# Window attention with a residual on one Trainium2 core: the residual adds go to ScalarE and GpSimd, the fill and the last stores are put in a new order

## The chip, the cores and the metric

The kernel runs on one core of a Trainium2 chip. A core has five engines that run side by side: TensorE (PE in the profile; PEld is its weight load), VectorE (DVE), ScalarE (ACT), GpSimd (POOL) and SyncE (SP), whose queue here starts nearly all transfers. They wait for each other by semaphores. The metric is the device time of one execution in microseconds (us). The shares and timelines come from one profiled execution.

## The reference

The input x is 32 images of 16 x 16 tokens with 96 channels, in float32. It is normalised per image in 32 groups of 3 channels, goes through attention in windows of 16 tokens with 3 heads of 32 and a relative position bias, and is added to the result:

```python
qkv = gn(x) @ Wqkv + bqkv                      # windows (32, 16) of 16 tokens
q, k, v = split(qkv, 3)                        # 3 heads of 32 each
attn = softmax(q * 32**-0.5 @ k.T + bias)      # 16 x 16 per window and head
y = x + (attn @ v) @ Wm + bm
```

## The kernel before

The 8192 tokens are worked through in 16 chunks of 512 tokens (two images), numbered c = 0 to 15; `LAST` is 15. Each engine has an order of work that is written out by hand: a fill for the first chunks, a loop, and an end. Every chunk goes through the same stages, spread over several periods of the loop, so that in one period the engines work on some five chunks.

- SyncE loads x into one of 8 slots (`load`), and TensorE transposes it (`transpose_x`, L778).
- VectorE takes per-channel statistics (`channel_stats`: two `bn_stats` of L593, then the squares of L596 and the sums of L597 and L599). TensorE averages them over groups (`group_stats_product`, L789, into the last columns of the bank `ps_y`), and VectorE reads that out (`group_means`, L607).
- GpSimd makes the scale and the shift of the normalisation of it (`variances` L334 to L339, `inverse_root` L347, `mean_shift` L353); ScalarE applies them (`normalised_x`, L428).
- TensorE makes K's second head (`k_second_head`, L800), K's first head with Q (`q_product`, L819) and K's third head with V (`v_product`, L829). ScalarE copies the second head (`copy_k1`, L442), the first head and Q (`copy_k0_q`, L450 and L451) and V (`copy_v`, L471). The third head is transposed by VectorE (`k_last_head`, L585) and copied half by ScalarE (`copy_k2`, L460), half by GpSimd (`copy_k2`, L368). SyncE spreads V over a block-diagonal layout by four transfers (`spread_v`).
- TensorE makes the scores (`scores`, L850) from Q and a block-diagonal K that holds the bias too. VectorE takes the row maxima (`row_maxima`, L614) and subtracts them (`less_max`, L623); ScalarE takes the exponentials (`exponentials`, L495); VectorE transposes them (`transpose_exp`, L634).
- TensorE multiplies them with V and a column of ones (`exp_v`, L869); VectorE takes reciprocals (L640), normalises (`normalise`, L650) and transposes the result (`transpose_o`, L657); TensorE multiplies it with Wm (`output_product`, L881).
- VectorE adds x to the result, straight out of `ps_y` (`residual`, L684), and SyncE stores it (`store`) from one of two buffers of `y_out`. For chunks 13 and 14 ScalarE copies the result out of PSUM (`copy_y`, L488) and GpSimd adds (`residual_end`, L386). The last chunk is done in two halves of 64 rows (`output_half` L891, `residual_half` L693, `store_half` L239), the second of them in two banks.

In the loop, TensorE's order is: transpose of x(c), output product (c-4), scores (c-2), K's second head (c-1), exp_v (c-3), group statistics product (c), Q (c-1), V (c-1). VectorE's is: K's last head (c-2), statistics (c), residual (c-4), row maxima and subtraction (c-2), reciprocals (c-3), group means (c), normalisation (c-3), transposed exponentials (c-2), transposed output (c-3). ScalarE's is: K's third head (c-1), normalised x(c), V (c-1), exponentials (c-1), K's second head (c), K's first head and Q (c). GpSimd's is: normalisation (c), K's third head (c-1).

Two waits of TensorE matter here. The scores of chunk c wait for both halves of the third head's copy, and the group statistics product waits until the bank that it shares with the output product has been read:

```python
pe.wait_ge(k2_act, n(c))            # scores(c)
pe.wait_ge(k2_pool, n(c))
pe.wait_ge(y_ready, n(c - 4))       # group_stats_product(c)
```

Of the kernel before, what the change touches and what calls it, by code (L numbers as in the profile page):

```python
# [34 lines left out]
P = 128  # L35
# [7 lines left out]
def build_preact_window_attention(nc, x, w_qkv, b_qkv, w_m, b_m, rel_table, out):  # L43
# [23 lines left out]
    with ExitStack() as ctx:  # L67
# [44 lines left out]
        y_sum = sb("y_sum", [P, 2, NB * C])  # L112

# [16 lines left out]
        y_half = (y_ps[1], ps_s)  # L130
# [54 lines left out]
        ON_POOL = (LAST - 2, LAST - 1)  # L185
# [11 lines left out]
        def columns(half):  # L197

            if half == 0:
                return [(0, NB * C)]  # L200
            return [(0, NB * C // 2), (NB * C // 2, NB * C)]
# [20 lines left out]
        def _(sp):  # L222
            def load(c):
                slot = c % X_SLOTS
                if c >= X_SLOTS:
                    sp.wait_ge(y_ready, n(c - X_SLOTS))
                sp.dma_start(x_in[:, slot, :], x_dram[c]).then_inc(x_loaded[slot], 16)

            def store(c):
                if c in ON_POOL:  # L230
                    sp.wait_ge(y_pool, ON_POOL.index(c) + 1)
                else:
                    sp.wait_ge(y_ready, n(c))
                sp.dma_start(out_dram[c], y_out[:, c % 2, :]).then_inc(y_stored[c % 2], 16)

            def store_half(half):
                rows = slice(half * P // 2, (half + 1) * P // 2)
                sp.wait_ge(y_ready, LAST - len(ON_POOL) + 1 + 2 * half)
                sp.dma_start(out_dram[LAST][rows, :], y_out[rows, LAST % 2, :]).then_inc(y_stored[LAST % 2], 16)  # L239
# [62 lines left out]
        def _(pool):  # L302
# [79 lines left out]
            def residual_end(c):  # L382
                par = c % 2
                pool.wait_ge(y_stored[par], uses(c - 2, 2))
                pool.wait_ge(y_copied, ON_POOL.index(c) + 1)
                nc.gpsimd.tensor_tensor(y_out[:, par, :], y_sum[:, par, :], x_in[:, c % X_SLOTS, :], ALU.add).then_inc(y_pool, 1)  # L386

# [5 lines left out]
            for c in range(1, CHUNKS):  # L393
# [8 lines left out]
            for c in ON_POOL:  # L402
                residual_end(c)

        @block.scalar
        def _(act):
# [78 lines left out]
            def copy_y(c):  # L485

                act.wait_ge(y_done, n(c))
# [32 lines left out]
            exponentials(1)  # L520
            copy_v(2)
# [5 lines left out]
            for c in range(4, CHUNKS):  # L527
# [13 lines left out]
            for c in ON_POOL:  # L541
                copy_y(c)

        @block.vector
        def _(dve):
# [108 lines left out]
            def transpose_part(c, part, b0, b1):  # L654

                dve.wait_ge(o_normed, n(c) + part)
                nc.vector.transpose(by_pair(o_t[0:C, c % 2, :])[:, b0 * PPB:b1 * PPB],  # L657
# [20 lines left out]
            def residual(c):  # L678
                par = c % 2

                if c >= 2:
                    dve.wait_ge(y_stored[par], uses(c - 2, 2))
# [3 lines left out]
            def residual_half(half):  # L686
                rows = slice(half * P // 2, (half + 1) * P // 2)

                if half == 0:
                    dve.wait_ge(y_stored[LAST % 2], uses(LAST - 2, 2))  # L690
                for group, (c0, c1) in enumerate(columns(half)):
                    dve.wait_ge(y_done, LAST + 1 + half + group)
                    nc.vector.tensor_tensor(y_out[rows, LAST % 2, c0:c1], y_half[group][rows, c0:c1],  # L693
                                            x_in[rows, LAST % X_SLOTS, c0:c1], ALU.add).then_inc(y_ready, 1)
# [17 lines left out]
            less_max(0)  # L712
            transpose_exp(0)
            k_last_head(2)
            group_means(3)
# [6 lines left out]
            channel_stats(4)  # L722
            residual(0)
# [5 lines left out]
            normalise(1)  # L729
            transpose_exp(2)  # L730
            transpose_o(1)
# [23 lines left out]
            if LAST - 2 not in ON_POOL:  # L755
                residual(LAST - 2)
            transpose_o(LAST - 1)
            last_outputs()
            if LAST - 1 not in ON_POOL:
                residual(LAST - 1)  # L760
# [4 lines left out]
        def _(pe):  # L765
# [15 lines left out]
            def group_stats_product(c):  # L781
# [4 lines left out]
                if c >= 4:  # L786
                    pe.wait_ge(y_ready, n(c - 4))
# [96 lines left out]
            def output_half(half):  # L884
# [4 lines left out]
                for group, (c0, c1) in enumerate(columns(half)):  # L889
                    for b in range(c0 // C, c1 // C):  # L890
                        last = nc.tensor.matmul(y_half[group][rows, b * C:(b + 1) * C], o[:, b, rows], w_m_sb[:, :],  # L891
# [94 lines left out]
```

## Time and profile before

| | before |
|---|---|
| median of 3 runs | 107.76 us (107.61 to 107.81) |
| the profiled execution: its time | 107.67 us |
| the profiled execution: its span | 106.0 us |
| TensorE matmul busy | 94.5 us (89%) |
| VectorE busy | 83.4 us (79%) |
| ScalarE busy | 76.5 us (72%) |
| GpSimd busy | 40.8 us (38%) |
| granted TensorE clock | full speed in every slice |

The span runs from the first to the last event of the profiled execution; 1.67 us of that execution's time lie around it. Busy shares are means over the fill, the loop and the end, which have different limits; start times in the timelines count from the span's start.

### The profile page before, as it was taken

The page shows a single profiled execution, that of the slowest core. Times are in us where ns is not written, and L with a number is a line of the kernel's source. Part 1 is how long each engine was busy: PE and PEld are TensorE (multiplying, and loading weights), DVE is VectorE, ACT ScalarE, POOL GpSimd, SP SyncE. Part 2 cuts the span into 40 slices and gives each one's busy share as a digit, 9 for nine tenths or more (in the row PEclk, how much of TensorE's full clock was granted, in tenths as well). Part 3 has the DMA queues.
Part 4 walks back from the last instruction along what each step waited for, and adds up shares of the span by engine and source line. Part 5 has one row for each costly group of instructions (what it writes and reads, how often), then busy time and mean ns, then how long its engine had stood idle before and what let it go on. Part 6 is the DMA issues. An engine that isn't in the chain of part 4 may idle for free.

```text
span 106.0 us, 3829 instructions
## 1 busy us (share of the span) xinstructions
PE 94.5 (89%) x1410; PEld 76.6 (72%) x1410; DVE 83.4 (79%) x246; ACT 76.5 (72%) x155; POOL 40.8 (38%) x124
## 2 busy tenths in 40 slices
PE   5869997899999999999999999999999999997840
PEld 5756474658888888787888888878787886766730
DVE  6674473599989898989898989889898986778950
ACT  6946849983959687877869595959595959998210
POOL 6933261431506152524233342525161607323330
PEclk9999999999999999999999999999999999999999
DMA  2443652221513434251526151433131323300024
GB/s 73 121 112 125 137 162 75 76 78 33 148 57 78 153 80 152 62 163 45 160 71 176 52 182 33 139 110 114 35 119 25 88 68 93 114 0 6 23 92 114
DMA packets 8647, 9.92 MB, mean 94 GB/s; under 512 B 2643, under 2 KB 8628, under 8 KB 8628
## 3 DMA queue, kind: packets, MB, share of 16 engines
q1 hardware_dynamic: 8628, 9.68, 31.5%
q8 instruction: 11, 0.18, 0.7%
q14 instruction: 8, 0.07, 0.2%
HBM read 3.30 MB, written 3.15 MB: 61 GB/s over the span
## 4 chain that ended last, share of the span: by engine, by line
PE 66%; DVE 12%; issue 7%; ACT 4%; DMA 4%; POOL 2%; DVEq 0%; POOLq 0%; ACTq 0%
PE ps_q L819 12%; PE ps_v L829 11%; PE ps_y L881 11%; PE ps_s L850 10%; PE ps_ok L869 9%; PE ps_x L778 6%; PE ps_ok L800 3%; DMA x_in<-in_x_dram 2%; PE ps_y L789 2%; DVE chan_parts L593 2%; DVE shifted L623 2%; DVE row_max L614 2%; DMA out_dram<-y_out 2%; DVE o_t L657 1%; DVE o_n L650 1%
## 5 line engine op out<-in xcount | busy, mean ns | idle before, releaser
L829 PEld LDWEIGHTS ps_v<-w_qkv_sb,xn_t 128*128 128x128 f32 x128 | 16.6, 191 | 6.9 <-issue 6.2
L495 ACT ACTIVATE expd<-shifted 128x384 f32<-128x384 f32 (+1 forms) x17 | 8.4, 502 | 14.9 <-DVE shifted L623 14.9
L428 ACT ACTIVATE xn_t<-ps_x,shift,rstd 96x256 f32<-96x256 f32 x32 | 16.2, 556 | 3.9 <-POOL shift L353 3.5
L869 PE MATMUL ps_ok<-v_bd,exp_t 128*32 128x132 f32 x384 | 17.6, 276 | 0.9 <-DVE exp_t L634 0.9
L819 PE MATMUL ps_q<-xn_t,w_qkv_sb 128*128 128x512 f32 x32 | 17.9, 641 | 0.0
L334 POOL TENSOR_TENSOR mean_sq<-group_stats 96x2 f32<-96x2 f32 x14 | 2.7, 192 | 38.1 <-DVE group_stats L607 38.1
L829 PE MATMUL ps_v<-w_qkv_sb,xn_t 128*128 128x128 f32 x128 | 17.0, 276 | 0.4 <-ACT v_sb L471 0.4
L881 PE MATMUL ps_y<-w_m_sb,o_t 128*128 128x96 f32 x120 | 16.3, 279 | 0.2 <-DVE o_t L657 0.2
L850 PE MATMUL ps_s<-k_bd,q_t 128*32 128x96 f32 x496 | 13.8, 248 | 2.9 <-POOL k_bd L368 2.1
L881 PEld LDWEIGHTS ps_y<-w_m_sb,o_t 128*128 128x128 f32 x120 | 14.5, 191 | 1.8 <-issue 0.9
L800 PE MATMUL ps_ok<-xn_t,w_qkv_sb 128*32 128x512 f32 x30 | 15.7, 605 | 0.0
L850 PEld LDWEIGHTS ps_s<-k_bd,q_t 128*32 128x32 f32 x496 | 10.8, 109 | 5.6 <-issue 4.9
L593 DVE BATCH_NORM_STATS2 chan_parts<-ps_x 96x6 f32<-96x256 f32 x32 | 12.1, 418 | 3.1 <-PE ps_x L778 1.9
L869 PEld LDWEIGHTS ps_ok<-v_bd,exp_t 128*32 128x32 f32 x384 | 13.6, 108 | 1.3 <-issue 1.1
L347 POOL TENSOR_TENSOR rstd<-var_eps,mhalf_t 96x2 f32<-96x2 f32 x16 | 11.5, 716 | 4.7 <-DVE var_eps L576 2.6
L614 DVE TENSOR_REDUCE row_max<-ps_s 128x12 f32<-128x384 f32 (+1 forms) x16 | 8.7, 543 | 4.7 <-PE ps_s L850 4.5
L368 POOL COPY k_bd<-k_t 32x128 f32<-32x128 f32 x32 | 9.2, 287 | 7.1 <-DVE k_t L585 2.7
L650 DVE TENSOR_TENSOR o_n<-ps_ok,o_rcp 96x512 f32<-96x512 f32 (+1 forms) x17 | 11.1, 653 | 0.3
L657 DVE STREAM_TRANSPOSE o_t<-o_n 96x512 f32<-96x512 f32 (+1 forms) x17 | 10.9, 642 | 0.1
L778 PE MATMUL ps_x<-ident,x_in 128*96 128x128 f32 x64 | 10.2, 284 | 0.6 <-ACT xn_t L428 0.4
L634 DVE STREAM_TRANSPOSE exp_t<-expd 128x384 f32<-128x384 f32 (+1 forms) x17 | 9.1, 541 | 1.9 <-ACT expd L495 1.9
L442 ACT COPY k_bd<-ps_ok 32x512 f32<-32x512 f32 x16 | 9.3, 580 | 1.1 <-PE ps_ok L810 0.8
(66 smaller groups left out, 137.7 us busy)
## 6 DMA issues: line engine op xcount, KB each, us to landing
x_in<-in_x_dram SPq DMA_DIRECT2D x16, 192.0 KB, 2.5
out_dram<-y_out SPq DMA_DIRECT2D x15, 192.0 KB, 2.1
v_bd<-v_sb SPq DMA_DIRECT2D x56, 49.5 KB, 2.0
k_bd<-k_bd SPq DMA_DIRECT2D x1, 192.0 KB, 3.2
out_dram<-y_out SPq DMA_DIRECT2D x2, 96.0 KB, 2.4
k_bd<-k_bd SPq DMA_DIRECT2D x1, 180.0 KB, 3.6
pair_rel<-in_L_conv_rel_table_dram SPq DMA_DIRECT2D x8, 1.2 KB
w_qkv_sb<-in_L_conv_Wqkv_dram SPq DMA_DIRECT2D x1, 108.0 KB
```

The source lines that it names most:

```text
L347: nc.gpsimd.tensor_tensor(rstd[:, par, :], var_eps[:, :], mhalf_t[:, :], ALU.pow).then_inc(rstd_steps, 1)
L428: last = nc.scalar.activation(dst, src, ACT.Identity, bias=shift[:, par, i:i + 1], scale=rstd[:, par, i:i + 1])
L593: last = nc.vector.bn_stats(chan_parts[:, i, :], ps_x[c % 2][0:C, :, i * half:(i + 1) * half])
L650: nc.vector.tensor_tensor(o_n[:, b0:b1, :, :], ps_o[:, b0:b1, :, 0:D], o_rcp[:, b0:b1, :].unsqueeze(3).broadcast_to([C, b1 - b0, PPB, D]), ...
L657: nc.vector.transpose(by_pair(o_t[0:C, c % 2, :])[:, b0 * PPB:b1 * PPB], o_n[:, b0:b1, :, :].rearrange("c b j (t p) -> c (b j) t p", t=NB) ...
L778: last = nc.tensor.transpose(ps_x[c % 2][0:C, b, :], x_in[:, slot, b * C:(b + 1) * C], ident[:, :])
L800: nc.tensor.matmul(ps_k1, w_qkv_sb[:, C + D:C + 2 * D], xn_t[:, par, :], start=True, stop=True, tile_position=(0, C)).then_inc(k1_done, 1)
L819: nc.tensor.matmul(ps_q[:, :], w_qkv_sb[:, 0:C + D], xn_t[:, par, :], start=True, stop=True).then_inc(q_done, 1)
L829: last = nc.tensor.matmul(ps_v[:, b, :], xn_t[:, par, b * P:(b + 1) * P], w_qkv_sb[:, 2 * C - D:3 * C], start=True, stop=True)
L850: last = nc.tensor.matmul(pair_s.rearrange("q h k -> q (h k)"), q_t[:, par, pair, :], k_bd[:, par, pair, :, :].rearrange("r h k -> r (h k) ...
L869: last = nc.tensor.matmul(ps_o[h * D:(h + 1) * D, b, :, :], exp_t[:, par, b, h, :], v_bd[:, par, :, b, h, :], start=True, stop=True, tile_ ...
L881: last = nc.tensor.matmul(y_ps[0][:, b * C:(b + 1) * C], o[:, b, :], w_m_sb[:, :], start=True, stop=True)
```

## The change

The residual add of most chunks leaves VectorE: ScalarE copies the product out of PSUM into `y_sum`, and GpSimd adds x into `y_out`. VectorE keeps the add of chunk 12 (`ON_VECTOR`) and those of the last chunk's halves, which now write to a buffer of their own (`y_last`) and are read from one bank. In VectorE's loop the group means come ahead of the reciprocals, the transposed output and K's last head (now of chunk c-1, so one loop turn earlier) ahead of the transposed exponentials. ScalarE copies K's second head ahead of the exponentials, with the copy of the result ahead of that. The fill of each engine has a new order. SyncE spreads V ahead of the load and stores one chunk later; the store of chunk 14 is issued by ScalarE.

```diff
+        y_last = sb("y_last", [P, NB * C])
-        y_half = (y_ps[1], ps_s)
-        ON_POOL = (LAST - 2, LAST - 1)
+        ON_VECTOR = LAST - 3
+        def copied_sums(c):
+            return n(c) if c < ON_VECTOR else c
...
             def load(c):
                 slot = c % X_SLOTS
                 if c >= X_SLOTS:
-                    sp.wait_ge(y_ready, n(c - X_SLOTS))
+                    sp.wait_ge(y_pool, copied_sums(c - X_SLOTS))
...
             def store(c):
-                if c in ON_POOL:
-                    sp.wait_ge(y_pool, ON_POOL.index(c) + 1)
+                if c == ON_VECTOR:
+                    sp.wait_ge(y_ready, 1)
                 else:
-                    sp.wait_ge(y_ready, n(c))
+                    sp.wait_ge(y_pool, copied_sums(c))
...
             for c in range(CHUNKS):
-                if X_AHEAD + 2 <= c + X_AHEAD + 2 < CHUNKS:
-                    load(c + X_AHEAD + 2)
                 if not copied_at_end(c):
                     spread_v(c)
-                if 0 <= c - 2:
-                    store(c - 2)
-            store(LAST - 1)
+                if c + X_AHEAD + 2 < CHUNKS:
+                    load(c + X_AHEAD + 2)
+                if 0 <= c - 3:
+                    store(c - 3)
+            store(LAST - 2)
             store_half(0)
             store_half(1)
...
         def _(pool):
+            def residual(c):
+                par = c % 2
+                if c >= 2:
+                    pool.wait_ge(y_stored[par], uses(c - 2, 2))
+                pool.wait_ge(y_copied, copied_sums(c))
                 nc.gpsimd.tensor_tensor(y_out[:, par, :], y_sum[:, par, :], x_in[:, c % X_SLOTS, :], ALU.add).then_inc(y_pool, 1)
+                pool.wait_ge(y_pool, copied_sums(c))
...
                 copy_k2(c - 1)
+                if c >= 4:
+                    residual(c - 4)
...
         def _(act):
             def copy_y(c):
+                if c >= 2:
+                    act.wait_ge(y_pool, copied_sums(c - 2))
                 act.wait_ge(y_done, n(c))
...
+            copy_k1(1)
             normalised_x(2)
-            copy_k1(1)
             copy_v(1)
+            copy_k2(1)
             exponentials(0)
             copy_k0_q(1)
-            copy_k2(1)
-
+            normalised_x(3)
+            copy_k2(2)
             copy_k1(2)
-            copy_k2(2)
-            normalised_x(3)
             copy_k0_q(2)
             exponentials(1)
+            copy_y(0)
             copy_v(2)
...
                     copy_v(c - 1)
+                if c - 3 != ON_VECTOR:
+                    copy_y(c - 3)
+                copy_k1(c)
                 exponentials(c - 1)
-                copy_k1(c)
                 copy_k0_q(c)
...
+            act.wait_ge(y_pool, copied_sums(LAST - 1))
+            nc.scalar.dma_start(out_dram[LAST - 1], y_out[:, (LAST - 1) % 2, :]).then_inc(y_stored[(LAST - 1) % 2], 16)
...
         def _(dve):
             def residual_half(half):
                 rows = slice(half * P // 2, (half + 1) * P // 2)
-                if half == 0:
-                    dve.wait_ge(y_stored[LAST % 2], uses(LAST - 2, 2))
...
+                dve.wait_ge(y_done, LAST + 1 + half)
+                nc.vector.tensor_tensor(y_last[rows, :], y_ps[1][rows, :], x_in[rows, LAST % X_SLOTS, :],
+                                        ALU.add).then_inc(y_ready, 1)
...
             row_maxima(0)
             less_max(0)
+            group_means(3)
             transpose_exp(0)
             k_last_head(2)
-            group_means(3)
+            channel_stats(4)
...
-            for c in range(5, CHUNKS + 1):
-                k_last_head(c - 2)
-                if c < CHUNKS:
-                    channel_stats(c)
-                residual(c - 4)
+            for c in range(5, CHUNKS):
+                channel_stats(c)
                 row_maxima(c - 2)
                 less_max(c - 2)
+                group_means(c)
                 reciprocals(c - 3)
-                if c < CHUNKS:
-                    group_means(c)
                 normalise(c - 3)
+                transpose_o(c - 3)
+                k_last_head(c - 1)
                 transpose_exp(c - 2)
-                if c < CHUNKS:
-                    transpose_o(c - 3)
...
         def _(pe):
             def group_stats_product(c):
                 if c >= 4:
-                    pe.wait_ge(y_ready, n(c - 4))
+                    pe.wait_ge(y_copied, copied_sums(c - 4))
...
+            group_stats_product(2)
             k_second_head(1)
-            group_stats_product(2)
             transpose_x(3)
             v_product(1)
             scores(0)
+            group_stats_product(3)
             q_product(1)
+            v_product(2)
             transpose_x(4)
-            v_product(2)
-            group_stats_product(3)
             k_second_head(2)
             exp_v(0)
+            q_product(2)
             scores(1)
-            q_product(2)
...
             output_product(0)
+            scores(2)
             k_second_head(3)
-            scores(2)
             group_stats_product(4)
```

## Rows read from the trace of the kernel before

**Rows 1.** Waits: engine, line waited for, total us, times, longest.

```profile
PE ps_s L850 <- POOL k_bd L368: 2.1, 11, 0.2
```

**Rows 2.** Timeline of TensorE, one period: start, duration, what, idle before it.

```profile
50.34 1.08 PE L881 MATMUL ps_y<-w_m_sb,o_t 128*128 128x96 f32 x8
51.61 0.87 PE L850 MATMUL ps_s<-k_bd,q_t 128*32 128x96 f32 x32 [0.19 <-POOL k_bd L368]
...
53.43 0.24 PE L789 MATMUL ps_y<-chan_stats,group_avg 96*32 96x8 f32 x6
...
54.56 1.05 PE L829 MATMUL ps_v<-w_qkv_sb,xn_t 128*128 128x128 f32 x8
```

**Rows 3.** Timeline of TensorE: the scores of chunks 3 and 14.

```profile
28.52 1.06 PE L881 MATMUL ps_y<-w_m_sb,o_t 128*128 128x96 f32 x8
29.54 0.87 PE L850 MATMUL ps_s<-k_bd,q_t 128*32 128x96 f32 x32
...
90.27 0.87 PE L850 MATMUL ps_s<-k_bd,q_t 128*32 128x96 f32 x32 [0.20 <-POOL k_bd L368]
```

**Rows 4.** Timeline of VectorE in the same period.

```profile
53.90 0.10 DVE L607 TENSOR_REDUCE group_stats<-ps_y 96x4 f32<-96x8 f32 x1
...
55.70 0.27 DVE L585 STREAM_TRANSPOSE k_t<-ps_v 128x128 f32<-128x128 f32 x1
...
56.88 0.16 DVE L596 TENSOR_TENSOR chan_sq<-chan_parts 96x4 f32<-96x4 f32 x1
...
57.15 0.56 DVE L684 TENSOR_TENSOR y_out<-ps_y,x_in 128x384 f32<-128x384 f32 x1
```

**Rows 5.** Timeline of GpSimd in the same period.

```profile
56.28 0.62 POOL L368 COPY k_bd<-k_t 32x128 f32<-32x128 f32 x2
```

**Rows 6.** Timeline of ScalarE in the same period.

```profile
53.85 0.52 ACT L495 ACTIVATE expd<-shifted 128x384 f32<-128x384 f32 x1 [1.12 <-DVE shifted L623]
...
56.22 0.60 ACT L460 COPY k_bd<-k_t 32x128 f32<-32x128 f32 x2
...
57.76 0.47 ACT L471 COPY v_sb<-ps_v 128x384 f32<-128x384 f32 x1
```

**Rows 7.** Timeline of GpSimd at the end: the add of chunk 13.

```profile
98.61 1.00 POOL L386 TENSOR_TENSOR y_out<-y_sum,x_in 128x384 f32<-128x384 f32 x1 [1.48 <-ACT y_sum L488]
```

**Rows 8.** Timelines of TensorE, VectorE and ScalarE in the fill.

```profile
12.06 0.24 PE L789 MATMUL ps_y<-chan_stats,group_avg 96*32 96x8 f32 x6
...
14.50 0.87 PE L850 MATMUL ps_s<-k_bd,q_t 128*32 128x96 f32 x32
...
13.22 0.16 DVE L607 TENSOR_REDUCE group_stats<-ps_y 96x4 f32<-96x8 f32 x1 [1.44 <-PE ps_y L789]
...
19.24 0.12 DVE L607 TENSOR_REDUCE group_stats<-ps_y 96x4 f32<-96x8 f32 x1
...
21.56 1.01 ACT L428 ACTIVATE xn_t<-ps_x,shift,rstd 96x256 f32<-96x256 f32 x2 [0.32 <-POOL shift L353]
```

**Rows 9.** Timelines of TensorE, VectorE and SyncE's queue at the end.

```profile
101.37 0.49 PE L891 MATMUL ps_s<-w_m_sb,o_t 128*64 128x96 f32 x4
...
101.51 0.94 DVE L693 TENSOR_TENSOR y_out<-ps_x,x_in 64x384 f32<-64x384 f32 x2 [0.58 <-DMA out_dram<-y_out]
...
102.54 1.17 SPq L239 DMA_DIRECT2D out_dram<-y_out  x2
```

**Rows 10.** Timelines of GpSimd and VectorE at the start.

```profile
1.66 0.54 POOL L312 TENSOR_SCALAR_AFFINE_SELECT group_avg<-group_avg 96x96 f32<-96x96 f32 x1
2.27 0.88 POOL L316 TENSOR_SCALAR_AFFINE_SELECT group_avg<-group_avg 96x96 f32<-96x96 f32 x1
...
7.05 0.71 POOL L347 TENSOR_TENSOR rstd<-var_eps,mhalf_t 96x2 f32<-96x2 f32 x1 [1.54 <-DVE var_eps L576]
...
1.84 0.90 DVE L554 COPY q_t<-ident 32x1024 f32<-32x1024 f32 x1
...
7.59 0.16 DVE L596 TENSOR_TENSOR chan_sq<-chan_parts 96x4 f32<-96x4 f32 x1
```

More of the change, by code:

```diff
@@ L195, in parts @@
             return [(0, 0, NB)]
-        def columns(half):
-            if half == 0:
-                return [(0, NB * C)]
-            return [(0, NB * C // 2), (NB * C // 2, NB * C)]
+        def copied_sums(c):
+            return n(c) if c < ON_VECTOR else c
         def uses(c, slots):
@@ L237, in store_half @@
                 rows = slice(half * P // 2, (half + 1) * P // 2)
-                sp.wait_ge(y_ready, LAST - len(ON_POOL) + 1 + 2 * half)
-                sp.dma_start(out_dram[LAST][rows, :], y_out[rows, LAST % 2, :]).then_inc(y_stored[LAST % 2], 16)
+                sp.wait_ge(y_ready, 2 + half)
+                sp.dma_start(out_dram[LAST][rows, :], y_last[rows, :]).then_inc(y_stored[LAST % 2], 16)
             def load_pair_rel():
@@ L401, in _ @@
             copy_v_end(LAST)
-            for c in ON_POOL:
-                residual_end(c)
+            residual(LAST - 2)
+            residual(LAST - 1)
         @block.scalar
@@ L540, in _ @@
             exponentials(LAST)
-            for c in ON_POOL:
-                copy_y(c)
+            copy_y(LAST - 2)
+            copy_y(LAST - 1)
+            act.wait_ge(y_pool, copied_sums(LAST - 1))
+            nc.scalar.dma_start(out_dram[LAST - 1], y_out[:, (LAST - 1) % 2, :]).then_inc(y_stored[(LAST - 1) % 2], 16)
         @block.vector
@@ L656, in transpose_part @@
                 dve.wait_ge(o_normed, n(c) + part)
+                if c >= 2:
+                    dve.wait_ge(y_done, n(c - 2))
                 nc.vector.transpose(by_pair(o_t[0:C, c % 2, :])[:, b0 * PPB:b1 * PPB],
@@ L679, in residual @@
                 par = c % 2
[L681 to L682 removed]
+                dve.wait_ge(y_stored[par], uses(c - 2, 2))
                 dve.wait_ge(y_done, n(c))
@@ L687, in residual_half @@
                 rows = slice(half * P // 2, (half + 1) * P // 2)
-                if half == 0:
-                    dve.wait_ge(y_stored[LAST % 2], uses(LAST - 2, 2))
[L691 to L694, printed above, removed]
+                dve.wait_ge(y_done, LAST + 1 + half)
+                nc.vector.tensor_tensor(y_last[rows, :], y_ps[1][rows, :], x_in[rows, LAST % X_SLOTS, :],
+                                        ALU.add).then_inc(y_ready, 1)
             make_constants()
@@ L720, in _ @@
             less_max(1)
-            channel_stats(4)
-            residual(0)
             transpose_exp(1)
@@ L729, in _ @@
             normalise(1)
+            transpose_o(1)
+            k_last_head(3)
             transpose_exp(2)
-            transpose_o(1)
-            for c in range(5, CHUNKS + 1):
-                k_last_head(c - 2)
-                if c < CHUNKS:
-                    channel_stats(c)
-                residual(c - 4)
+            for c in range(5, CHUNKS):
+                channel_stats(c)
                 row_maxima(c - 2)
                 less_max(c - 2)
+                group_means(c)
                 reciprocals(c - 3)
-                if c < CHUNKS:
-                    group_means(c)
                 normalise(c - 3)
+                transpose_o(c - 3)
+                k_last_head(c - 1)
                 transpose_exp(c - 2)
-                if c < CHUNKS:
-                    transpose_o(c - 3)
+            residual(ON_VECTOR)
+            row_maxima(LAST - 1)
+            less_max(LAST - 1)
+            reciprocals(LAST - 2)
+            normalise(LAST - 2)
+            transpose_exp(LAST - 1)
             k_last_head(LAST)
@@ L754, in _ @@
             transpose_exp(LAST)
-            if LAST - 2 not in ON_POOL:
-                residual(LAST - 2)
             transpose_o(LAST - 1)
             last_outputs()
-            if LAST - 1 not in ON_POOL:
-                residual(LAST - 1)
             residual_half(0)
@@ L888, in output_half @@
                 o = o_t[:, LAST % 2, :].rearrange("c (b p) -> c b p", b=NB)
-                for group, (c0, c1) in enumerate(columns(half)):
-                    for b in range(c0 // C, c1 // C):
-                        last = nc.tensor.matmul(y_half[group][rows, b * C:(b + 1) * C], o[:, b, rows], w_m_sb[:, :],
-                                                start=True, stop=True, tile_position=(0, half * P // 2))
-                    last.then_inc(y_done, 1)
+                for b in range(NB):
+                    last = nc.tensor.matmul(y_ps[1][rows, b * C:(b + 1) * C], o[:, b, rows], w_m_sb[:, :],
+                                            start=True, stop=True, tile_position=(0, half * P // 2))
+                last.then_inc(y_done, 1)
             pe.wait_ge(warm_ready, 1)
```

10 lines of the change are left out of this document (2 added, 8 removed).

## The prediction

> **What bounds the kernel now.** I read the engine shares first, then the waits, then one period engine by engine, then the fill and the end. Call S(k) the start of the scores product of chunk k. Between S(3) and S(14) the kernel repeats one pattern: 29.54 to 90.27 is 60.73 us, eleven periods of 5.52 [rows 3]. The reader is to see that TensorE never rests there but once a period: the scores find the third head of K not yet copied by GpSimd, 0.19 idle each time, 2.1 us in 11 periods [rows 1, 2]. The wait costs more than its idle time: from the output product to the scores it is 1.27 us in such a period (50.34 to 51.61), and 1.02 where nothing is waited for (28.52 to 29.54) [rows 2, 3]. So a period without it is 5.52 - 0.25 = 5.27, and no edit off TensorE can bring it lower. What ends last is a chain, not an engine's load: the group statistics product at 53.43, the group means on VectorE at 53.90, GpSimd's normalisation up to its K copies at 56.28, the next scores at 51.61 + 5.55 = 57.16 [rows 2, 4, 5]. Ahead of S(3), and in the 15.7 us of the span behind S(14), other chains rule.
>
> **The change, part by part. 1. The residual's work.** It leaves VectorE (0.56 us a chunk [rows 4]) and comes back as a ScalarE copy, 0.47 by V's copy of the same size [rows 6], and a GpSimd add of 1.00 [rows 7]. The 0.56 in itself is worth nothing: it stands ahead of the row maxima, which wait for the scores anyway. ScalarE has room: 1.12 us idle ahead of the exponentials [rows 6]. The new copy takes 0.5 of that; K's second head, now ahead of the exponentials too, cannot start before its product ends, which stands just ahead of 53.43 in TensorE's order. Some 0.6 from 53.5 gives 54.1 for the exponentials' 53.85. That 0.25 is hidden: transposed, they are needed only in the next period; without this cover they would hold TensorE. GpSimd is free from the end of its K copies, 56.28 + 0.62 = 56.90, to the next means, 53.90 + 5.52 = 59.42 [rows 4, 5]; an add of 1.00 leaves 1.5 of it.
>
> **2. The chain that ends last.** VectorE does the group means ahead of the reciprocals now: they can start when the product is done, 53.43 + 0.24 and a hand-off, some 53.70, not 53.90. GpSimd needs 2.38 from there to its K copies (53.90 to 56.28): 56.08. The copies need K's transpose too, which now waits for V and no longer stands behind two other transposes: V ends at 54.56 + 1.05 = 55.61 [rows 2], the transpose then takes 0.3, and GpSimd starts some 0.1 later, 56.05. Both paths allow 56.08 for 56.28: 0.20 earlier, so a period of 5.32 against the floor of 5.27. ScalarE's half of these copies ends sooner than GpSimd's (56.22 + 0.60 for 56.90). The transposed exponentials now wait behind K's transpose till about 56.5, and are read only behind the next scores (57.16): over half a microsecond to spare.
>
> **3. A new wait.** The group product now waits for the ScalarE copy (before: for VectorE's residual, over at 57.71, 1.2 us ahead of the product at 58.95). Behind it on TensorE stand the Q and V products, so all that follows. V's copy starts at 57.76, 0.60 behind its scores [rows 6]; the new copy 0.49 later, ending 1.57 behind them; with the 0.26 by which the scores follow the end of the K copies (56.90 to 57.16) TensorE could go on at 1.83. The product comes now at 53.43 - 51.61 = 1.82 [rows 2]. That is a tie. I charge the tie 0.04: 5.36 a period. Bounds: 5.27 (no wait at all) and 5.52 (the new wait eats the gain). Part 2 and 3 together: 11 x 5.36 - 60.73 = -1.77 us, between -2.75 and 0.
>
> **4. The fill.** The group product of chunk 2 moves ahead of K's second head. Its matmuls are over at 12.06 + 0.24 = 12.30, yet the means wait till 13.22, as its signal comes only behind the second head [rows 8]; in front of it they can start at 12.33. The product of chunk 3 moves ahead of Q(1) and V(2), and its means ahead of the first transposed exponentials. Scores(0) start 0.17 later for the product now in front, 14.67; they take 0.9, row maxima and subtraction 1.1 behind them, so the means of chunk 3 start at about 16.7 for 19.24, and xn(3) at 19.0 for 21.56 [rows 8]. From there ScalarE is the chain: xn 0.9, then K's third head, second head, first head and Q, 0.6 each as in [rows 6]: Q(2) is there at 22.4, and scores(2) with it. Maxima, means (behind K's second head of chunk 3, so 24.4), subtraction, exponentials at 25.2, then five ScalarE pieces of chunk 3 give S(3) = 28.4 for 29.54: -1.15. Between -0.5 (only the first move pays) and -1.5.
>
> **5. The end.** The last adds waited 0.58 us for a store, since they wrote into a buffer still being stored, and the half that ends last had its store issued second in a stretch of 1.17 us, so at 102.54 + 0.58 = 103.1 [rows 9]. With a buffer of its own the first half is added while the second product runs. That ends at 101.37 + 0.49 = 101.86, its add 0.56 later, and its store goes out at about 102.5: -0.6. The store of chunk 14 leaves by ScalarE's queue and stands no longer in front. Against it: the K copy of some 0.6 ahead of the exponentials of chunk 14 pushes the last normalisation back; I charge a quarter, 0.15 (bounds 0 and 0.6). Together -0.5, between 0 and -0.6. What changes places on SyncE has time to spare: the spreading of V ahead of a load or store starts behind V's copy, 0.60 + 0.47 behind the scores, and the add that these wait for has ended by then (1.00 from 0.26 ahead of the scores).
>
> **Sum.** -1.15 - 1.77 - 0.5 = -3.4. The profiled execution took 107.67 (span 106.0 and 1.67 around it), the median of the runs is 107.76. 107.67 - 3.4 = 104.3.
>
> **One way into memory for two engines.** GpSimd's add will run from 5.2 to 6.2 us behind S. VectorE's squares and sums of the next chunk's statistics, with both inputs in SBUF, started 1.18 behind K's transpose (55.70 to 56.88 [rows 4]); with the transposed exponentials between, they start about 5.6 behind S. No row of before has such an add beside them. Rows speak for a stall: of two GpSimd selections of one shape, the one that began while VectorE's copy of 32x1024 from SBUF to SBUF was under way took 0.88 us, the other 0.54 [rows 10]. And one against: VectorE's squares at 7.59 started 0.17 ahead of the end of a GpSimd power with both inputs in SBUF, and took their usual 0.16. If the add does hold them, they wait till 6.3, so the row maxima start 1.2 behind the scores and not 0.93, the means 0.27 late too, and through the chain of part 2 the period is 4.62 plus the add: 5.62 at 1.00 us. The Trainium skill (SBUF — State Buffer, Who interferes with whom) says that a VectorE instruction with two SBUF inputs contends with a GpSimd instruction that reads SBUF. By that rule the time would be that of rival 2, 107.1, and not the sum's 104.3; the squares beside the power do not agree with it, though a power on two columns reads little.
>
> **Rivals.** (1) The tie of part 3 is lost: the group product waits each period and the period stays 5.52. For it: the margin is 0.01 us. Against: ScalarE's hand-off to TensorE need not cost GpSimd's 0.26. 107.67 - 1.15 - 0.5 = 106.0. (2) The stall at the squares: 11 x (5.62 - 5.52) = +1.1; 107.67 + 1.1 - 1.65 = 107.1. (3) Slower: the same stall, with an add that takes longer in the loop than its 1.00 at the end. It decides from the point where the periods eat fill and end: 1.65 / 11 = 0.15 on 5.52, so a period of 5.67, an add of 1.05 us. It stops growing at 5.75, where the squares get in ahead of the add: 107.67 + 2.5 - 1.65 = 108.5. (4) The change does not do what it says: ScalarE, with some 0.6 us of room left in a period, becomes the chain in fill and periods, and earlier means buy nothing: 107.7.
>
> **How the numbers follow.** Forecast 0.56 (own range 103.4 to 105.2), rival 1 0.12, rival 2 0.16, rival 3 0.10, rival 4 0.06. The range: its lower end is the forecast with 5.30 a period, 0.66 less, and 0.1 more from the fill; the upper takes in rivals 1 and 2. 103.5 to 107.3. A measurement of this kernel can tell about 0.2% from no change. Forecast and rivals 1 and 2 are faster by more: 0.84; rival 4 within it: 0.06; rival 3 slower: 0.10.
>
> **What would show it.** In the trace after: S(3) near 28.4; periods of 5.32 to 5.4; the scores' wait for GpSimd gone or under 0.1; the group product's wait for ScalarE's copy at most a few hundredths (rival 1: 0.2); the squares 0.8 behind the start of their statistics (rivals 2 and 3: 1.4 or more, with an add of 1.0 or more beside them); the last adds waiting for TensorE and for no store. The prediction is wrong if a period is over 5.45, or if S(3) is not half a microsecond earlier.

## The result and the profile after

The changed kernel took 106.34 us (median of 6 runs, 105.73 to 106.65); before, on the same chip, 107.83 (6 runs, 107.61 to 108.73). The ratio is 0.9841, with an interval of [0.9807, 0.9875]: faster by 1.6%, 1.5 us, where 3.4 were forecast. The profiled execution took 105.8, its span 103.7. Ratios compare runs in the chip's fast state; one run of the study, 107.47 us in the repeat of the changed kernel, was in a slow one and is left out of its ratio.

The loop first. These are the starts of the scores of chunks 3, 4, 5, 9, 10 and 14 in the timeline of TensorE (start, duration, what, idle before it and its releaser), to be held against [rows 3]:

```profile
28.24 0.87 PE L856 MATMUL ps_s<-k_bd,q_t 128*32 128x96 f32 x32 [0.16 <-ACT k_bd L463]
33.90 0.87 PE L856 MATMUL ps_s<-k_bd,q_t 128*32 128x96 f32 x32 [0.27 <-POOL k_bd L366]
39.30 0.87 PE L856 MATMUL ps_s<-k_bd,q_t 128*32 128x96 f32 x32 [0.34 <-POOL k_bd L366]
...
60.88 0.87 PE L856 MATMUL ps_s<-k_bd,q_t 128*32 128x96 f32 x32 [0.34 <-POOL k_bd L366]
66.63 0.87 PE L856 MATMUL ps_s<-k_bd,q_t 128*32 128x96 f32 x32 [0.34 <-POOL k_bd L366]
...
88.20 0.87 PE L856 MATMUL ps_s<-k_bd,q_t 128*32 128x96 f32 x32 [0.34 <-POOL k_bd L366]
```

The reader is to see three kinds of period. S(3) comes at 28.24 for 29.54, 1.30 earlier. The first period is 5.66. Nine periods are 5.38 to 5.40 (33.90 to 60.88 is five, 66.63 to 88.20 four). One, 60.88 to 66.63, is 5.75. S(3) to S(14) is 59.96 us for 60.73, and from S(14) to the end of the span it is 15.5 for 15.7.

One ordinary period, S = 50.09, in the timelines of VectorE, GpSimd, ScalarE and TensorE (engine in the third column), against [rows 2, 4 to 6]:

```profile
49.94 1.00 DVE L606 TENSOR_TENSOR chan_sq<-chan_parts 96x4 f32<-96x4 f32 x1
50.87 0.15 DVE L607 TENSOR_SCALAR chan_stats<-chan_parts 96x4 f32<-96x4 f32 x1
...
51.05 0.55 DVE L624 TENSOR_REDUCE row_max<-ps_s 128x12 f32<-128x384 f32 x1
51.71 0.56 DVE L633 TENSOR_TENSOR shifted<-ps_s,row_max 128x384 f32<-128x384 f32 x1
52.18 0.15 DVE L617 TENSOR_REDUCE group_stats<-ps_y 96x4 f32<-96x8 f32 x1
...
53.89 0.30 DVE L595 STREAM_TRANSPOSE k_t<-ps_v 128x128 f32<-128x128 f32 x1
...
49.92 1.01 POOL L386 TENSOR_TENSOR y_out<-y_sum,x_in 128x384 f32<-128x384 f32 x1
...
54.61 0.61 POOL L366 COPY k_bd<-k_t 32x128 f32<-32x128 f32 x2
...
50.74 0.49 ACT L493 COPY y_sum<-ps_y 128x384 f32<-128x384 f32 x1
51.85 0.58 ACT L445 COPY k_bd<-ps_ok 32x512 f32<-32x512 f32 x1 [0.63 <-PE ps_ok L806]
52.45 0.52 ACT L500 ACTIVATE expd<-shifted 128x384 f32<-128x384 f32 x1
...
51.65 0.24 PE L795 MATMUL ps_y<-chan_stats,group_avg 96*32 96x8 f32 x6
...
54.11 1.04 PE L887 MATMUL ps_y<-w_m_sb,o_t 128*128 128x96 f32 x8
55.48 0.87 PE L856 MATMUL ps_s<-k_bd,q_t 128*32 128x96 f32 x32 [0.34 <-POOL k_bd L366]
```

The group product starts at S + 1.56 (before 1.82 [rows 2]) and waits for no copy of ScalarE. The means follow at S + 2.09, not because of that product, whose matmuls are over at S + 1.80, but because VectorE comes to them behind the row maxima and the subtraction. From the means it is 2.43 to GpSimd's K copies and 0.87 from those to the next scores: 2.09 + 2.43 + 0.87 = 5.39. GpSimd's K copies are what the scores still wait for (views of waits: engine, line waited for, total, times, longest; before in [rows 1]):

```profile
ACT k_bd L445 <- PE ps_ok L806: 6.7, 11, 0.7
PE ps_s L856 <- POOL k_bd L366: 3.6, 11, 0.3
DVE y_out L695 <- DMA out_dram<-y_out: 1.5, 1, 1.5
DVE shifted L633 <- DVE row_max L624: 0.5, 1, 0.5
```

The last two are places that the prediction knew nothing of. In VectorE's timeline they are a stop of 0.46 ahead of the subtraction of chunk 9, in the long period, and a wait of chunk 12's residual add for the store of chunk 10. That store is issued at 86.05 on SyncE's queue, behind four transfers that spread V; GpSimd's add for it had ended at 83.64. The last row of VectorE's is that of the last adds, against [rows 9]:

```profile
61.85 0.55 DVE L624 TENSOR_REDUCE row_max<-ps_s 128x12 f32<-128x384 f32 x1
62.85 0.56 DVE L633 TENSOR_TENSOR shifted<-ps_s,row_max 128x384 f32<-128x384 f32 x1 [0.46 <-DVE row_max L624]
...
88.92 0.56 DVE L695 TENSOR_TENSOR y_out<-ps_y,x_in 128x384 f32<-128x384 f32 x1 [1.54 <-DMA out_dram<-y_out]
89.39 0.55 DVE L624 TENSOR_REDUCE row_max<-ps_s 128x12 f32<-128x384 f32 x1
...
99.12 1.14 DVE L701 TENSOR_TENSOR y_last<-ps_x,x_in 64x384 f32<-64x384 f32 x2 [0.39 <-PE ps_x L896]
```

In the timeline of SyncE's queue, with the stores of the two last halves:

```profile
83.58 2.42 SPq L270 DMA_DIRECT2D v_bd<-v_sb  x4
86.05 11.74 SPq L232 DMA_DIRECT2D out_dram<-y_out  x4
...
99.70 1.18 SPq L237 DMA_DIRECT2D out_dram<-y_last  x2
```

The fill, against [rows 8]: the means of chunk 2 come at 12.23 for 13.22, those of chunk 3 at 16.39 for 19.24, xn(3) at 18.74 for 21.56. In VectorE's and ScalarE's timelines:

```profile
12.23 0.16 DVE L617 TENSOR_REDUCE group_stats<-ps_y 96x4 f32<-96x8 f32 x1 [0.58 <-PE ps_y L795]
...
16.39 0.15 DVE L617 TENSOR_REDUCE group_stats<-ps_y 96x4 f32<-96x8 f32 x1
...
18.74 1.01 ACT L431 ACTIVATE xn_t<-ps_x,shift,rstd 96x256 f32<-96x256 f32 x2 [0.35 <-POOL shift L351]
```

The account of the profiled execution: 107.67 - 1.30 (fill) - 0.77 (eleven periods) - 0.23 (end) = 105.4, and 2.1 us lie around the span now for 1.67: 105.8. The median lies 0.5 above that, as the six spans run from 103.7 to 104.6.

### The profile page after: what moved, and what is told of

It is laid out like the page before. It is cut to its first block and busy times, and to the rows that moved or that the text cites. A ratio compares the mean times of both kernels' runs of the same rounds, so it can differ in the third digit from the quotient of the medians.

```text
span 103.7 us, 3869 instructions
## 1 busy us (share of the span) xinstructions
PE 92.2 (89%) x1410; PEld 76.0 (73%) x1410; DVE 86.0 (83%) x233; ACT 80.9 (78%) x167; POOL 52.8 (51%) x136
## 5 line engine op out<-in xcount | busy, mean ns | idle before, releaser
L386 POOL TENSOR_TENSOR y_out<-y_sum,x_in 128x384 f32<-128x384 f32 x14 | 14.1, 1007 | 4.4 <-ACT y_sum L493 3.4
L875 PEld LDWEIGHTS ps_ok<-v_bd,exp_t 128*32 128x32 f32 x384 | 14.3, 108 | 1.7 <-issue 1.3
L669 DVE STREAM_TRANSPOSE o_t<-o_n 96x512 f32<-96x512 f32 (+1 forms) x17 | 11.4, 671 | 0.5
L606 DVE TENSOR_TENSOR chan_sq<-chan_parts 96x4 f32<-96x4 f32 x16 | 10.5, 659 | 0.6
```

The costliest lines, as they stand in the source:

```text
L875: last = nc.tensor.matmul(ps_o[h * D:(h + 1) * D, b, :, :], exp_t[:, par, b, h, :], v_bd[:, par, :, b, h, :], start=True, stop=True, tile_ ...
```

## The experiments

The theories behind the missing 2 us: the held squares, rival 2's mechanism, lengthen periods, the odd one above all (theory A of the first two expectations, held against B, by which ScalarE paces the periods and the odd one is part of the program); the add of chunk 12 waits for a store; the store that ScalarE issues lengthens the time around the span (X); what VectorE stops at is a place in its own stream of instructions (P); and for the loop, VectorE's order alone makes the gain (M). All kernels compute the whole result. Ratios are against the kernel before on the same chip.

**Again.** The changed kernel itself, on the chip of the next three. 

> The changed kernel once more, for a second trace. Theory A (GpSimd's add holds VectorE's squares for a microsecond, so VectorE has no idle time left ahead of the row maxima and any delay there goes straight to TensorE): periods of 5.39 us, the squares at 1.0 us beside the add, and odd periods of 5.7 at places that differ from trace to trace. Theory B (ScalarE paces the periods, the odd one is part of the program): the same odd period between the scores of chunks 9 and 10. Time 105.7 to 106.7.

106.18 us in the median of five runs, ratio 0.985 [0.9823, 0.9877]. The odd period is at the same chunk (61.20 to 66.96), and not at another place as theory A had it; that ScalarE paces the periods does not follow, as it has idle time in each. The store of chunk 10 is issued at 86.37, and chunk 12's add waits 2.06 for it, to 89.76; that execution has a span of 104.6 and took 106.6. Of the 0.9 by which this span exceeds the first trace's, 0.33 lie ahead of S(14) and 0.52 between S(14) and the last half's store, where this wait stands:

```profile
89.76 0.56 DVE L695 TENSOR_TENSOR y_out<-ps_y,x_in 128x384 f32<-128x384 f32 x1 [2.06 <-DMA out_dram<-y_out]
```

**The add behind the statistics.** GpSimd's add waits until VectorE has done the next chunk's statistics, so that nothing runs beside the squares.

```diff
                 if c >= 4:
+                    if c + 1 < CHUNKS:
+                        pool.wait_ge(stats_ready, n(c + 1))
                     residual(c - 4)
```

> GpSimd's add waits until the statistics of the next chunk are done, so nothing holds the squares. Theory A: squares back at 0.16 us, row maxima 0.93 behind the scores and waiting for them by some 0.3, periods of 5.36, odd periods of 5.7 hidden by that idle time: 1.0 us less than the changed kernel in the median, 105.3. Theory B: squares short too, but periods and time stay, 106.3.

105.78 (105.67 to 106.11), ratio 0.9826 [0.981, 0.9841]. In VectorE's timeline the squares are back at their 0.16, and what they held up turns into a wait for the scores:

```profile
49.98 0.16 DVE L608 TENSOR_TENSOR chan_sq<-chan_parts 96x4 f32<-96x4 f32 x1
...
51.03 0.56 DVE L626 TENSOR_REDUCE row_max<-ps_s 128x12 f32<-128x384 f32 x1 [0.70 <-PE ps_s L858]
```

The scores run from 50.11, so the maxima start at S + 0.92 instead of 0.96; ordinary periods are 5.38 for 5.39, and the odd one stays, at 5.73. The hold is real and costs 0.01 to 0.03 us a period; it is not what makes the odd period, and theory A's 105.3 is missed.

**Chunk 12 into a buffer of its own.** VectorE's add no longer waits for a store.

```diff
+        y_vec = sb("y_vec", [P, NB * C])
...
                 if c == ON_VECTOR:
                     sp.wait_ge(y_ready, 1)
+                    sp.dma_start(out_dram[c], y_vec[:, :]).then_inc(y_stored[c % 2], 16)
+                    return
...
-                dve.wait_ge(y_stored[par], uses(c - 2, 2))
                 dve.wait_ge(y_done, n(c))
-                nc.vector.tensor_tensor(y_out[:, par, :], y_ps[0], x_in[:, c % X_SLOTS, :], ALU.add).then_inc(y_ready, 1)
+                nc.vector.tensor_tensor(y_vec[:, :], y_ps[0], x_in[:, c % X_SLOTS, :], ALU.add).then_inc(y_ready, 1)
```

> The add of chunk 12 on VectorE writes to a buffer of its own and waits for no store. Theory A (the end lost what it did not gain because this add waits 1.5 us for the store of chunk 10): that wait gone, row maxima of chunk 14 at 0.93 behind their scores for 1.19, 0.2 to 0.3 us less in a quiet run and up to 0.9 where the store lands later: 105.7 in the median. Rival: the end is set by the exponentials behind K's copy, the wait is covered: no change, 106.3.

105.64 (105.63 to 105.68), ratio 0.9808 [0.9795, 0.9822]. The add waits for TensorE, and the row maxima of chunk 14 follow their scores (88.33) by 0.92; behind the store's wait it was 1.19:

```profile
88.03 0.56 DVE L696 TENSOR_TENSOR y_vec<-ps_y,x_in 128x384 f32<-128x384 f32 x1 [0.53 <-PE ps_y L888]
89.25 0.56 DVE L626 TENSOR_REDUCE row_max<-ps_s 128x12 f32<-128x384 f32 x1 [0.67 <-PE ps_s L857]
```

The spread of the runs, 0.9 us in the changed kernel, is 0.05. The own buffer is worth 0.45 us against the run beside it (0.985 - 0.9808 of 107.7). So this wait is at least a part of what moved the changed kernel's median above its fastest runs. It is not the only thing that spreads runs: the next kernels with this buffer spread over 0.3 us, 1.1 (one fill) and 0.4 (chunk 14's store from SyncE).

**Both edits**, as shown, in one kernel. 

> Both edits together. Theory A: the sum of both, 104.6 to 105.0, close to what was forecast for the change. Rivals of both: 106.3.

105.4 (105.25 to 105.57), ratio 0.9785 [0.9772, 0.9798]; span 103.5. The stop is still ahead of the subtraction of chunk 9, and the forecast sum of both gains, 104.6 to 105.0, is missed.

**One tiny fill, and ten.** To the kernel with both edits, VectorE instructions that write a column nobody reads are added at its start; `range(10)` in the second kernel.

```diff
             make_constants()
+            for i in range(1):
+                nc.vector.memset(spare[:, i:i + 1], 0.0)
             channel_stats(0)
```

> Both edits of before, and one tiny VectorE fill more at the start, hidden by the wait for the first transposes. In all five traces VectorE stands still for 0.47 us ahead of the subtraction of chunk 9, and the period there is 5.73 to 5.75. Theory P (the stop belongs to a place in VectorE's stream of instructions): it comes one instruction earlier in the program, ahead of the row maxima of chunk 9, where VectorE waits for the scores anyway: no odd period, 0.35 us less, 105.05. Theory Q (the stop belongs to chunk 9, its data or another engine): same stop, 105.4.

> The same with ten tiny fills. Theory P: the stop is ahead of an operation about ten instructions earlier in VectorE's program, near the normalisation or the transposed output of the turn before. Theory Q: ahead of the subtraction of chunk 9, as before. One look, for the trace alone.

With one: 105.59 (105.36 to 106.48), ratio 0.9818 [0.9787, 0.9848], so not faster than both edits alone. All loop periods behind the first are 5.36 to 5.38; the stop has moved to the subtraction of chunk 1, in the fill, and S(3) is late (28.64, for 28.21 with both edits). Neither theory had this: one instruction more was to bring the stop one instruction earlier (P) or to leave it (Q).

```profile
22.20 0.56 DVE L638 TENSOR_TENSOR shifted<-ps_s,row_max 128x384 f32<-128x384 f32 x1 [0.53 <-DVE row_max L629]
```

With ten, one run: 105.19, span 103.5, no stop anywhere, periods of 5.36 to 5.38 behind the first. And the time around the span, 2.1 with one fill, is 1.69.

**Chunk 14's store from SyncE.** Both edits, with that store between the two halves in SyncE's queue again.

```diff
             store_half(0)
+            store(LAST - 1)
             store_half(1)
...
-            act.wait_ge(y_pool, copied_sums(LAST - 1))
-            nc.scalar.dma_start(out_dram[LAST - 1], y_out[:, (LAST - 1) % 2, :]).then_inc(y_stored[(LAST - 1) % 2], 16)
```

> Both edits of before, with the store of chunk 14 back on SyncE's queue, between the two halves. Theory X (a transfer from a second engine's queue costs some 0.35 us outside the span, seen as 1.93 to 2.1 us around the span against 1.67): the span grows by the 0.6 by which the second half is issued later, less what the landings gain, and the time around it falls to 1.67: within 0.3 of 105.4. Rival Y (what lies around the span has another cause): still 1.95 around it, time 105.9 to 106.0.

105.1 (104.92 to 105.36), ratio 0.9759 [0.9743, 0.9776], the lowest of the study; 0.3 us under both edits (0.9785), with intervals that just touch. The time around the span is still 1.9 to 2.0, so theory X is wrong; what the store costs lies inside the span. With ScalarE's issue the last half store is sent off at 99.48 + 1.18 = 100.66 and the span ends 2.8 later; with SyncE's at 100.85 + 0.49 = 101.34, and 2.1 later (the halves land in 2.9 us there, in 2.1 here). Timelines of the queues of the kernel with both edits, then of this one:

```profile
99.48 1.18 SPq L239 DMA_DIRECT2D out_dram<-y_last  x2
...
99.83 0.37 ACTq L556 DMA_DIRECT2D out_dram<-y_out  x1
```

```profile
99.64 0.54 SPq L239 DMA_DIRECT2D out_dram<-y_last  x1
100.22 0.59 SPq L234 DMA_DIRECT2D out_dram<-y_out  x1
100.85 0.49 SPq L239 DMA_DIRECT2D out_dram<-y_last  x1
```

**The same store, alone, in the kernel before.**

```diff
-            store(LAST - 1)
             store_half(0)
...
+            act.wait_ge(y_pool, 2)
+            nc.scalar.dma_start(out_dram[LAST - 1], y_out[:, (LAST - 1) % 2, :]).then_inc(y_stored[(LAST - 1) % 2], 16)
```

> The kernel before, with the store of chunk 14 issued by ScalarE and nothing else changed. Theory X: some 2.0 us around the span for 1.67; the span up to 0.35 shorter, as the halves no longer queue behind that store: 107.6 to 107.8. Rival Y: 1.67 around it, 107.3 to 107.4.

108.05 (107.83 to 108.29), ratio 1.0033 [1.0021, 1.0044]: slower by 0.35 us, where both expectations had a gain or no change, and 1.7 around the span as before. The last half is sent off earlier, at 103.29 for 103.71, but the span ends 3.1 behind that instead of 2.3. ScalarE's issue of this store costs 0.3 in either kernel.

**VectorE's order alone, in the kernel before.**

```diff
-            for c in range(5, CHUNKS + 1):
-                k_last_head(c - 2)
-                if c < CHUNKS:
-                    channel_stats(c)
+            for c in range(5, CHUNKS):
+                channel_stats(c)
                 residual(c - 4)
                 row_maxima(c - 2)
                 less_max(c - 2)
+                group_means(c)
                 reciprocals(c - 3)
-                if c < CHUNKS:
-                    group_means(c)
                 normalise(c - 3)
+                transpose_o(c - 3)
+                k_last_head(c - 1)
                 transpose_exp(c - 2)
-                if c < CHUNKS:
-                    transpose_o(c - 3)
...
```

> The kernel before with the new order of VectorE's loop alone: group means ahead of the reciprocals, transposed output and K's last head ahead of the transposed exponentials; the residual stays on VectorE, fill and end as before. Theory M (the shorter period comes from the order, and the residual's move is worth nothing by itself): periods of 5.38 to 5.40, S(3) at 29.5, 106.2 to 106.4. Rival N (the order needs the room that the move makes: statistics and residual together make the row maxima late): periods of 5.5 or more, 107.5 or more.

107.6 (107.27 to 108.46), ratio 0.9979 [0.9954, 1.0005]: no difference that can be told. Periods are 5.49 (S at 30.48, 35.97 ... 90.86). That execution was the slowest of ten, at 108.46: its first scores start at 15.51, for 14.50 before, and eight multiplications of the tile `warm_t` ahead of them take 1.92 us for 1.06. So runs spread at the start as well, and S(3) is not to be compared here. Theory M fails. K's second head product starts at S + 0.79 there, with xn not before; ScalarE still does that head's copy behind the exponentials, so that its K copies and xn come 0.35 later in the period than in the changed kernel (51.55, 0.90 ahead of S at 52.45, for 48.84, 1.25 ahead of 50.09). The group product stands at S + 1.80 and the means at S + 2.17.

**The changed kernel with VectorE's old order.** The same edit the other way round:

```diff
             for c in range(5, CHUNKS):
+                k_last_head(c - 2)
                 channel_stats(c)
                 row_maxima(c - 2)
                 less_max(c - 2)
-                group_means(c)
                 reciprocals(c - 3)
+                group_means(c)
                 normalise(c - 3)
-                transpose_o(c - 3)
-                k_last_head(c - 1)
                 transpose_exp(c - 2)
+                transpose_o(c - 3)
...
```

> The changed kernel with the old order of VectorE's loop; the residual stays on ScalarE and GpSimd, fill and end as changed. Theory M: periods back at 5.5, S(3) still near 28.3: 107.2 to 107.6. Rival N: periods of 5.4 and less, as the move pays: 106.3.

107.15 (106.63 to 108.06), ratio 0.9954 [0.9922, 0.9986]; periods of 5.47, the odd one 5.84 (62.44 to 68.28), with the stop ahead of the same subtraction though all comes some 1.5 us later (this execution, too, began late, with S(0) at 15.59). K's transpose comes late, and ScalarE and TensorE wait behind the transposes (view of waits):

```profile
PEld ps_y L887 <- DVE o_t L669: 2.9, 10, 0.6
ACT k_bd L463 <- DVE k_t L595: 2.8, 10, 0.5
```

So an ordinary period of 5.52 goes to 5.49 with VectorE's order alone, to 5.47 with the rest of the change alone and to 5.39 with both.

**The changed kernel with the ten fills and nothing else.** 

> The changed kernel with ten tiny VectorE fills at the start and nothing else. Theory P (a place in VectorE's stream of instructions cost the odd period): no odd period, 0.35 less in the span; and if the 2.05 around the span follow VectorE's stream as well, 1.7 there: 105.2 in a quiet run, 105.6 in the median, with the changed kernel's spread, since chunk 12 still waits for its store. Rival: 106.2 to 106.3 as the changed kernel.

105.45 (105.18 to 105.88), ratio 0.9782 [0.9749, 0.9816]; the changed kernel had 0.9841. Theory P holds here: ten instructions whose result nobody reads make it faster by some 0.6 us (0.9841 - 0.9782 of 107.8; the intervals touch, the rows below decide). Its scores of chunks 9 and 10:

```profile
60.95 0.87 PE L859 MATMUL ps_s<-k_bd,q_t 128*32 128x96 f32 x32 [0.32 <-POOL k_bd L367]
66.33 0.87 PE L859 MATMUL ps_s<-k_bd,q_t 128*32 128x96 f32 x32 [0.32 <-POOL k_bd L367]
```

5.38 for 5.75; around the span 1.7 for 2.1. What else lies near the stop is in the trace's table of transfer queues (packets, MB, share of 16 engines), where q14 is one of two queues that move instructions. In the changed kernel, 63 to 64 us, just behind the stop that ends at 62.85:

```profile
q14 instruction: 1, 0.01, 3.6%
```

With the ten fills, 59 to 61 us; from 61 to 66 that queue moves nothing:

```profile
q14 instruction: 2, 0.02, 2.6%
```

So a packet of instructions moved with the fills, and the stop went. That the one causes the other is not shown. The other traces leave it open: each stop at chunk 9 has a packet of that queue within about 1 us behind it, and with one fill there is none from 62 to 71; but the kernel before with VectorE's order alone has one from 63 to 64 and no stop. What does part the traces is the end. In the six without a stop that queue moves a packet in the last 5 us of the span, in the eight with one its last packet comes 15 us or more ahead of the end. So the time around the span may go with that late packet and not with the stop. The Trainium skill (Runtime: NRT & Kernel Launch, Instruction fetch mechanics) says that each engine fetches its instructions in blocks by its own queue, and that crossing from one block to the next is mostly hidden. The traces show two queues that move instructions, without telling whose they are, and place an unhidden 0.46 us beside a packet of one.

**All together.** The add behind the statistics, chunk 12 in its own buffer, chunk 14's store from SyncE and ten fills, by the edits shown above. 

> The changed kernel with GpSimd's add behind the statistics, a buffer of its own for chunk 12, all stores on SyncE, and ten tiny VectorE fills. If the parts add up: 105.1 less 0.35 for the odd period, and less 0.25 if the time around the span falls to 1.7: 104.5 to 104.75. If they don't, 105.1.

105.22 (104.91 to 106.27), ratio 0.9773 [0.9729, 0.9816]; periods of 5.36 to 5.39 behind the first, span 103.3 in the profiled execution, 1.7 around it. The gains do not add up to the 104.5 to 104.75 expected: its fastest run is level with that of the kernel with chunk 14's store from SyncE (104.92), which has no fills, and the spread is back with chunk 12 in its own buffer, for a reason that no row shows.

## Why the prediction was right or wrong

The direction and the fill were right, the size was not: 104.3 was forecast, 106.34 measured, a gain of 1.5 us for 3.4. Rival 1's 106.0 lies nearer, but by chance: its mechanism did not occur. The parts, with what each measured:

- **Part 4, the fill**: right. S(3) came 1.30 earlier for 1.15, by the moves named (means of chunk 2 at 12.23 for a forecast 12.33, of chunk 3 at 16.39 for 16.7).
- **Part 2, the chain that ends last**: right as a chain, 0.03 out in the period (5.39 for 5.36). The means stand at S + 2.09, as worked out. But what sets them is VectorE's subtraction, not the product; and GpSimd needed 2.43, not 2.38. The sentence that the scores' wait for GpSimd would be gone or under 0.1 was wrong: it is 0.33, as TensorE is ready earlier than before and the chain is not. So 5.27 was no floor either. Before, K's second head starts at S + 0.80, 0.05 behind the end of xn, and seems to have waited for it; after, xn ends at S + 0.38, the head starts at S + 0.70 and the group product 0.26 earlier than before. From the output product to the scores it is now 1.37 (54.11 to 55.48), and 1.02 without a wait, so TensorE alone would need some 5.39 - 0.35 = 5.04: an estimate that no run tests.
- **Part 3, the tie**: there was none. ScalarE's copy ends 1.14 behind the scores (50.74 + 0.49), not 1.57, since ScalarE copies K's third head and makes xn 0.3 earlier (1.25 ahead of the scores, before 0.94 [rows 6]); the product starts at S + 1.56 without a wait. Rival 1 is out.
- **Parts 2 and 3 as a term of the sum, eleven periods at 5.36: failed**, -0.77 for -1.77. Nine of the eleven cost 0.31 of that. The first is 5.66: the fill brings S(3) so early that xn for the next chunk ends only at 29.07, and K's second head waits for it, 0.89 behind the scores where the loop has 0.70 (in most other traces with this fill that period is 5.8). The odd one is 5.75, with VectorE's stop of 0.46, and I had taken all periods as one. The runs with fills show that it moves or goes with the instructions ahead of it; the held squares and chunk 9's work are out.
- **Part 5, the end: failed** in two steps. "What changes places on SyncE has time to spare" was wrong for the store of chunk 10, which stands behind the spreading of V and for which chunk 12's add on VectorE waits 1.5 to 2.1 us; I had followed that queue for the loads and for GpSimd's adds, and not for the one add that stays on VectorE. And the store issued by ScalarE does not clear the way for the last half: it costs 0.3. In the profiled execution this second step is the whole miss. The last half is sent off 12.68 behind S(14) (100.88) for 13.44 (103.71 [rows 9]), 0.76 earlier and more than was forecast, but the span ends 2.8 behind that for 2.3; with the own buffer it is 12.59, so the wait for the store cost 0.09 there, and 0.5 more in the repeat. The last adds wait for TensorE and no store, as forecast. Together -0.23 for -0.5 in the profiled execution. The 0.5 by which the median lies above that is in part the same wait, as far as two traces show; the other runs left none.
- **The 1.67 around the span: failed** as a constant. It is 2.1 after, 1.7 with ten fills: 0.4 of the miss.
- **Rival 2, the held squares**: the mechanism is there, the price is not. The squares take 1.00 beside an add of 1.01, for 0.16 [rows 4]. Here the trace agrees with the rule weighed in the prediction (the Trainium skill, SBUF — State Buffer, Who interferes with whom). The add ends where it was put (6.2 behind the scores before it, S + 0.84 of the next), but the squares do not begin when it ends: they end with it (50.94 for 50.93). Only two short operations stand between them and the maxima, which start at S + 0.96, not 1.2. With 0.01 to 0.03 a period the rival's 107.1 is out, and so is rival 3.
- **Rival 4**: out; ScalarE has idle time in each period, 0.63 ahead of K's second head.

The miss of 2.0 us is then: eleven periods 1.0 (0.4 of it the stop, 0.3 the first period, 0.3 the nine others), the end 0.3, the time around the span 0.4, the spread between profiled execution and median 0.5, less 0.15 that the fill gave more. Of these the ten fills give back the stop and the time around the span, and the own buffer most of the spread in its own run, not in all that have it. Why an instruction of VectorE stops there, and why the time around the span goes with it, stays open.

## What to carry to other kernels

When stores or loads move in a queue, list every engine that waits for each of them, also the one instruction that keeps the old buffer: an exception in a pattern (here chunk 12) has its own wait. Two engines' orders that feed one closed chain are costed together: here VectorE's order alone bought 0.03 us a period, the rest of the change 0.05, and both 0.13. And before an unexplained period is laid to contention, put a few idle instructions at the start of an engine's stream; if the long period moves, it goes with the stream of instructions and not with the work.

## What the runs showed of the hardware

- VectorE's squares of 96x4, both inputs in SBUF, took 1.00 us beside a GpSimd add of 128x384 and 0.16 alone. In the long period they got in at 66.45, just ahead of the add, and the next instruction, with one input in SBUF, was held instead:

```profile
66.45 0.16 DVE L606 TENSOR_TENSOR chan_sq<-chan_parts 96x4 f32<-96x4 f32 x1
66.53 0.98 DVE L607 TENSOR_SCALAR chan_stats<-chan_parts 96x4 f32<-96x4 f32 x1
```

- VectorE stopped for 0.46 to 0.53 us, waiting for nothing but its own last instruction, at a place that one tiny instruction at the start moves by eight chunks. All eight traces with such a stop (of seven kernels) had 1.9 to 2.1 us around the span, all six without 1.7 to 1.8; only these six moved a packet of q14, one of the two instruction queues, in the last 5 us.
- With two queues storing at the very end, half stores landed in 2.8 to 3.1 us (ten traces); from one queue, with the same bytes in all, in 2.1 to 2.6 (four).
